# Transformer loop: the first feed-forward product at head 4, the values product of heads 0 to 3 at head 5, six turned heads kept

### Which function is being tuned?

```python
def _expert(x, Wqkv, bqkv, Wo, bo, g1, be1, W1, bf1, W2, bf2, g2, be2):
    qkv = x @ Wqkv.T + bqkv
    q, k, v = jnp.split(qkv, 3, axis=-1)          # 8 heads of 32
    attn = jax.nn.softmax(jnp.einsum('bhqd,bhkd->bhqk', q * scale, k), axis=-1)
    ctx = jnp.einsum('bhqk,bhkd->bhqd', attn, v).transpose(0, 2, 1, 3).reshape(b, s, d)
    ctx = ctx @ Wo.T + bo
    x = _layernorm(x + ctx, g1, be1)
    h = jax.nn.gelu(x @ W1.T + bf1, approximate=False)      # 256 -> 1024
    h = jax.nn.gelu(h @ W2.T + bf2, approximate=False)      # 1024 -> 256
    return _layernorm(x + h, g2, be2)
```

### What does the change do?

The two halves of the first feed-forward product move from behind head 5 to behind head 4, with their Gelus and the result's Gelu on ScalarE. The turned inverse and the values product of heads 0 to 3 move from behind head 4 to behind head 5, with the ScalarE copy of the inverse and the VectorE multiply (`context`) that drains the product. Since head 5 is then turned before heads 0 to 3 are read, `p_t` has six slots.

```diff
-TURNED = 5
-PE_EXTRAS = {0: ("inverse1", "values1"), 1: ("output", "turn_rows"), 2: ("queries",), 3: ("turn_middle",), 4: ("inverse0", "values0"),
-             5: ("first0", "first1"), 7: ("second",)}
+TURNED = 6
+PE_EXTRAS = {0: ("inverse1", "values1"), 1: ("output", "turn_rows"), 2: ("queries",), 3: ("turn_middle",),
+             4: ("first0", "first1"), 5: ("inverse0", "values0"), 7: ("second",)}
...
# TensorE
-                    if hd == 4 and i < tiles:
+                    if hd == 4 and i:
+                        first(i - 1, 0)
+                        first(i - 1, 1)
+                    if hd == 5 and i < tiles:
                         turn_inverse(i, 0)
                         mix(i, 0)
-                    if hd == 5 and i:
-                        first(i - 1, 0)
-                        first(i - 1, 1)
...
# ScalarE
-                    if hd == 4 and i < tiles:
-                        keep_inverse(i, 0)
-                    if hd == 5:
+                    if hd == 4:
                         if 0 < i <= tiles:
                             hidden(i - 1, 0)
                             hidden(i - 1, 1)
                         if i >= 2:
                             result(i - 2)
+                    if hd == 5 and i < tiles:
+                        keep_inverse(i, 0)
...
# VectorE
-                    if hd == 4 and i < tiles:
+                    if hd == 5 and i < tiles:
                         context(i, 0)
```

### What did one profiled run look like?

How to read it: one execution, slowest core, us unless ns; L and a number is a source line. 1 busy time by engine, 2 the same in 40 slices (tenths; PEclk the granted TensorE clock), 3 DMA queues, 4 the chain that set the end, 5 groups by cost and what they waited for, 6 DMA issues and landing times. The chain is left out here.

```text
span 3416.6 us, 52562 instructions
## 1 busy us (share of the span) xinstructions
PE 2692.3 (79%) x18611; PEld 2115.4 (62%) x18611; DVE 1641.9 (48%) x3209; ACT 1103.5 (32%) x2099; POOL 492.9 (14%) x758
## 2 busy tenths in 40 slices
PE   6988598699777689866957888888888888735695
PEld 4867597599467444454636777777777777524453
DVE  3636321322257312333326777777777777433353
ACT  2323121122132100001105555555555555323242
POOL 0000122122021000000000111111111111100077
PEclk9989699699689699977988999999999999857797
DMA  4000122243231010112671311342343431120100
GB/s 114 1 7 1 54 88 74 75 126 110 56 87 41 25 56 0 30 22 98 237 235 53 101 60 38 105 116 70 103 136 96 132 96 31 40 50 1 41 25 25
DMA packets 122566, 243.92 MB, mean 71 GB/s; under 512 B 30040, under 2 KB 69682, under 8 KB 118480
## 3 DMA queue, kind: packets, MB, share of 16 engines
q1 hardware_dynamic: 108592, 203.06, 19.2%
q0 software_dynamic: 13728, 37.64, 4.5%
HBM read 451.99 MB, written 53.98 MB: 148 GB/s over the span
## 5 line engine op out<-in xcount | busy, mean ns | idle before, releaser
L2190 PE MATMUL tx_ring<-g_ident,tx_p 128*128 128x128 f32 x2552 | 427.6, 299 | 129.1 <-issue 46.1
L2190 PEld LDWEIGHTS tx_ring<-g_ident,tx_p 128*128 128x128 f32 x2552 | 315.6, 151 | 223.4 <-issue 63.6
L2408 DVE TENSOR_REDUCE tx_neg_max<-tx_scores 128x1 f32<-128x1354 f32 x232 | 362.3, 1562 | 46.5 <-PE tx_scores L2178 46.5
L2415 DVE COPY tx_p_t<-tx_ring 128x512 f32<-128x512 f32 x464 | 306.9, 687 | 135.8 <-PE tx_ring L2190 130.6
L2315 ACT ACTIVATE tx_p<-tx_scores,tx_neg_max 128x1354 f32<-128x1354 f32 x232 | 322.4, 1390 | 97.2 <-DVE tx_neg_max L2408 96.8
L2178 PE MATMUL tx_scores<-tx_keys,tx_queries 96*128 96x512 f32 (+1 forms) x696 | 222.2, 432 | 31.6 <-DMA tx_queries<-tx_q_hi 31.3
L2322 ACT ACTIVATE tx_p_t<-tx_ring 128x384 f32<-128x384 f32 x232 | 113.4, 489 | 356.7 <-PE tx_ring L2190 355.7
L2229 PE MATMUL tx_ring<-tx_p_t,tx_values 128*32 128x128 f32 x5104 | 151.5, 274 | 21.4 <-ACT tx_p_t L2322 20.9
L1297 PE MATMUL sro_ring<-sro_we,sr_h 128*128 128x512 f32 x352 | 155.6, 601 | 6.1 <-DMA sro_we<-_L_ffn_expert_out_weight 6.1
L2229 PEld LDWEIGHTS tx_ring<-tx_p_t,tx_values 128*32 128x32 f32 x5104 | 135.9, 110 | 35.1 <-ACT tx_p_t L2322 34.3
L2178 PEld LDWEIGHTS tx_scores<-tx_keys,tx_queries 96*128 96x128 f32 x696 | 128.1, 213 | 44.4 <-issue 32.1
(11 more groups left out here) (747 smaller groups left out, 5282.8 us busy)
## 6 DMA issues: line engine op xcount, KB each, us to landing
tx_keys<-expert_keys SPq DMA_DIRECT2D x696, 169.5 KB
lv1e_w<-in_L_ffn_W SPq DMA_DIRECT2D x232, 256.0 KB
tx_w<-in_L_ffn_W SPq DMA_DIRECT2D x58, 1024.0 KB
lv0e_w<-in_L_ffn_W SPq DMA_DIRECT2D x200, 256.0 KB
tx_values<-expert_values SPq DMA_DIRECT2D x58, 704.0 KB
tx_rows<-in_L_ffn_rows SPq DMA_DIRECT2D x29, 640.0 KB, 3.7
g_adj_t<-in_adj_t POOLq DMA_DIRECT2D x4, 3872.0 KB, 22.8
expert_values<-kv_v SPq DMA_DIRECT2D x8, 1408.0 KB, 5.7
```

The lines of the kernel that those rows point to most:

```text
L2190: last = nc.tensor.transpose(ring[u % 2][:, (t - t0) * P:(t - t0 + 1) * P], p[n % 2][:, t * P:(t + 1) * P], g.ident[:])
L2408: nc.vector.tensor_reduce(neg_max[:, n % 4:n % 4 + 1], sc[n % 2][:, 0:N], AX_X, ALU.max, negate=True)\
L2415: nc.vector.tensor_copy(p_t[:, n % TURNED, t0:t0 + nt, :], ring[u % 2][:, 0:nt * P].rearrange("p (t q) -> p t q", q=P))\
```

### What were the times without the change?

| what | value |
|---|---|
| median of 3 runs | 3418.93 us (3418.81 to 3420.36) |
| profiled execution, its own time | 3418.41 us, span 3416.6 us |
| PE, DVE, ACT busy over the span | 79%, 48%, 32% |
| 1760 to 2840 us, inside the loop: PE, DVE, ACT busy | 901.81, 758.04, 590.42 of 1080 us |
| mean granted TensorE clock in that stretch | 0.92 |
| granted clock, 2211.00 to 2213.30 us | 0.50 |
| output product of two tiles in a row starts at | 2200.74 and 2240.08 us |
| row maximum (DVE L2408), mean of one | 1562 ns |
| exponential (ACT L2315), mean of one | 1390 ns |

### What was predicted before the run?

TensorE, usually the limit, was taken to wait for ScalarE's copy, then for VectorE's chain before the second product. That chain ends 1.25 us later; 28 x 1.25 = 35 us more gave 3454 us, range 3425 to 3485.

### Faster or slower?

New time over old: 1.0104, so slower.

The changed kernel takes 3452.47 us (3452.23 to 3456.45) against 3418.87 us for the kernel before in the same runs: 33.6 us more, a ratio of 1.0104 with a 95% interval of 1.009 to 1.0118. Its profiled execution has a span of 3450.5 us, that of before 3416.6.

What follows compares the result with a forecast made beforehand.

Steps and rivals of the forecast that it cites:

- The values product has to wait for ScalarE's copy of head 5: Behind head 5, the values product needs the ring half that this copy frees, so it starts only at 2222.0.
- 8.49 us: On ScalarE, time from the feed-forward product's start (2218.86) to the end of the next head's last copy (2227.35), through Gelus and exponential.
- VectorE then has copies, a maximum, statistics and copies in a row before the second product: VectorE after the values product: copies 1.29 us from 2225.24, reduction 1.57, statistics 0.93, head 7's copies 1.29, ending at 2230.3.
- today's wait of 1.54 us: Before the change, head 7's turns wait 1.54 us for the exponential, while VectorE does its reduction and statistics.
- 1.25 us per tile: Second product starts at 2230.3 instead of 2229.08, taken as 1.25 us later; 28 tiles with both products give 35 us.
- The sixth slot only permits the later reading: The sixth slot of turned heads merely allows the values product to read later; no time was reckoned for it.
- The other side, 3402 us: If VectorE's reduction and statistics fit elsewhere, head 7's turns set the tile, 0.6 us less, about 3402 us; faster had 0.14.
- The clock may go either way by about a microsecond per tile: New sparse stretches may lower the granted clock longer or shift its low stretch, about a microsecond per tile either way.

### Why was the prediction right, and where a size was off?

The main cause of the 33.6 us: in the changed order VectorE's maximum for head 8 (head 0 of the next tile) and its closing statistics are no longer hidden by TensorE's wait for the exponential; they run behind the values product, in front of head 7's copies, which the second product needs. The values product can't use that wait, because it stands in it itself: its bank of the ring is freed by a ScalarE copy that comes behind the same exponential. A tile at the full granted clock (1.00 throughout) takes 39.54 us instead of 37.98. With VectorE's statistics moved into its idle time it takes 38.54, and the wait of head 7's last turns for VectorE falls from 1.15 to 0.17 us; with ScalarE's copy ahead of the exponential it takes 38.67, with both 37.67, which is less than before the change, and that kernel took 3369.82 us. So the loss comes with the two orders that the placement meets, and goes with them. The maximum was never moved by itself, so its share isn't shown. Nor was the kernel before run with the two orders, so what the placement alone is worth stays open.

Point by point:

- *The values product has to wait for ScalarE's copy of head 5, so it doesn't fill the wait for the exponential.* Right. Its wait is 1.71 us where it was 0.37, and falls to 0.41 when the copy alone goes ahead of the exponential. From the start of the first product to the end of that copy 8.49 us were reckoned; the trace has 2232.08 - 2223.44 = 8.64, as the first product now starts inside a low stretch of the clock and takes 3.99 us instead of 3.84.
- *VectorE then has copies, a maximum, statistics and copies in a row before the second product.* Right. Reckoned 5.08 us from the start of head 6's copies, measured 2240.37 - 2235.37 = 5.00. The prediction had the maximum and the statistics both inside today's wait of 1.54 us, which ended at 2227.07; the statistics ran on to 2227.81, beside the first turns, which changes nothing in the sum. VectorE idles 3.27 us ahead of the context multiply, and the statistics, which are ready then, don't pass it. The Trainium skill, "TensorE: Matmul & The Clock Gate", section "Architectural detail: the array is 16× 32×32, not 1× 128×128", says that ScalarE's and VectorE's queues are strictly first in, first out; this trace agrees, with that 3.27 us.
- *1.25 us per tile and 35 us in all, 3454 us.* The total was met: 3452.47. The 1.25 is a little small: the tile of the kind it was reckoned from, with one low stretch of the clock (at 0.50), lost 1.39 us (40.70 against 39.31), and a tile at the full clock lost 1.56. Most of the difference to the full-clock tile lies in what it was reckoned against: in the kernel before, the second product starts 15.58 us behind the turn of the inverse in the tile read (2213.50 to 2229.08), but only 15.33 us in a full-clock tile (2093.36 to 2108.69). The mean of all kinds was 1.27, as the kernel after had 23 low stretches in 20 tiles and the one before 25. At the full clock throughout, 28 x 1.56 = 44 us would have been lost. So part of the closeness of the total is luck with the clock.
- *The sixth slot only permits the later reading.* Right: with it alone the ratio to the kernel before was 1.0 (0.999 to 1.0011).
- *The other side, 3402 us, if the maximum and the statistics find room elsewhere.* They didn't by themselves. With the statistics moved into VectorE's idle time, and the rest as changed, a full-clock tile took 1.00 us less; with the copy moved as well the kernel took 3369.82 us, less than the 3402.
- *The clock may go either way by about a microsecond per tile.* For this change it moved less: it gave back about 8 us in all (28 x 1.27 against 28 x 1.56). For its relatives it moved more: with the copy alone moved ahead, half of the gain of 45.5 us over the changed kernel came from fewer low stretches; with the statistics alone moved, 19 tiles of the profiled execution had 37 of them, and the kernel took 3433.2 us with single runs from 3421.76 (mean granted clock 0.883) to 3450.3 (0.872).

What each half of the change does: the first feed-forward product alone, moved to behind head 4, makes a full-clock tile 1.72 us longer (3451.36 us in all); the values product alone, moved to behind head 5, makes it 0.91 us longer, but its runs scattered from 3413.08 to 3448.39 us. The first product moved alone costs as much as the whole change. But the two aren't clean halves: each puts both products behind one head and leaves nothing behind another (head 5, head 4), which the whole change doesn't. With the values product alone moved, the loss lies in front of the first product, where head 5 follows head 4 with nothing between. That the two together cost 1.56 us and not the sum, 2.63, is measured; that this is the reason wasn't tested by itself.

### What carries over to other kernels?

When an extra piece of work is moved into a wait, look first at what it needs itself: here its output bank came free only at the end of the same wait. Then look at which other engine used that wait, in program order, and what it has to do behind it now. Where engines run in order, moving short work that is ready across an instruction that blocks or is long (1.0 us of statistics here, a 0.5 us copy there) can be worth more than the placement cost: 1.00 + 0.87 = 1.87 us per tile here, against 1.56.

### What did the runs show of the hardware that was not expected?

The granted clock falls to 1.2 GHz (0.50) in some tiles and not in others, though TensorE was as busy just ahead of it. In the changed kernel, ahead of a fall and in it:

```profile
2217.40:2220.40 3.00, 1.70 (x11) 0.93 (x9) 3.00 (x4) 1.31 (x5) 1.56 (x2) 1.00 0.14 35
2220.40:2223.40 3.00, 2.85 (x12) 2.40 (x11) 2.40 (x6) 1.78 (x3) 0.00 (x0) 0.53 0.33 80
```

and the same heads of a tile in the changed kernel with the statistics and the copy moved, without a fall:

```profile
2114.51:2117.51 3.00, 1.70 (x11) 0.93 (x9) 3.00 (x4) 1.31 (x5) 1.54 (x2) 1.00 0.20 56
2117.51:2120.51 3.00, 2.81 (x20) 2.17 (x19) 2.96 (x6) 2.74 (x5) 0.00 (x0) 1.00 0.21 55
```

TensorE was busy 1.70 of 3.00 us in both. In the tiles read, a low stretch cost 1.33 us before the change (39.31 against 37.98) and 1.22 after it (40.76 against 39.54), but only 0.75 with the values product alone moved (39.64 against 38.89). What decides which tile is hit stays open. The Trainium skill, "TensorE: Matmul & The Clock Gate", section "What's actually happening", has two levels, 1.2 and 2.4 GHz; the rows agree, with 1.00 and values near 0.50 where a stretch lies inside a fall.

In the changed kernel with its copy of head 5 moved ahead of the exponential, ScalarE made that copy as the next instruction after the Gelus and took its table load (1.28 us) only behind it. The Trainium skill, "ScalarE: Activation LUTs", section "Table sets: the hidden batching unit", says that cheap functions such as the copy are in every set. The trace agrees: the copy took 0.49 us with no load in front of it.
